# Column-first copies of the query tiles, made by GpSimd, as the operand of the column logits

## The chip, the cores and the metric

The kernel runs on the 8 cores of one Trainium2 chip. Cores 0 to 3 work on the first image of the batch and cores 4 to 7 on the second; each core writes a quarter of the channels. There is no exchange between cores. The metric is the device time of the slowest core, in microseconds (us), and the time of a kernel is the median of its runs.

## The reference

```
x = x + attention(gn(x))        # this part is touched
x = x + spectral_mlp(gn(x))

qkv  = x.reshape(B, S, 768) @ qkv_w + qkv_b          # B=2, S=48*48=2304
attn = (q * scale) @ k.T                             # 12 heads of 64
rel_h = einsum('bhwc,hkc->bhwk', r_q, Rh)            # row logits
rel_w = einsum('bhwc,wkc->bhwk', r_q, Rw)            # column logits
attn = softmax(attn + rel_h[..., :, None] + rel_w[..., None, :])
out  = (attn @ v) @ proj_w + proj_b
```

For each query at (h, w), the row logits take a table that depends on its row h, and the column logits a table that depends on its column w. In one matmul of the row logits all queries of one image row share a weight, in one of the column logits all queries of one image column do.

## The kernel before

The program has three stages: `prepare` (group norm, the products for q, k and v, the relative logits, the first pair's maxima), `attend` (scores, softmax, weighted sum and projection for six pairs of heads) and `mix` (the spectral layer). The change touches `prepare` alone.

Every engine has an instruction queue of its own, written out by hand and executed in order; semaphores tie the queues together. TensorE runs the products in the order of `PRODUCTS`: the tiles q0 and k0 in turns (10 products), then q1 to q5, then k1 to k5, five products a tile (four of 480 queries and one of 384). A product is 18 matmuls, three passes over six channel tiles; x and the weights are split into a high and a low part for this (`split_x`, `split_w`, on VectorE). `bias` on ScalarE moves each product out of PSUM, for a query tile into `row[:, o % 2]`, which holds the 2304 queries of pair `o` row by row, 128 channels (two heads of 64) on the partitions. `split_qk` on VectorE splits it, and SyncE stores it.

The relative logits of pair `o` ride inside the products of a later tile (i = o + 2): `rel_groups` hands out six groups per pair, g0 to g2 for the rows and g3 to g5 for the columns, and `relate(o, g)` issues one group between two matmuls of a product. g0, g1, g2 and g3 lie in the second to the fifth product of the tile, g4 and g5 in the first product of the next. A group is 32 matmuls (16 rows or columns by two heads) of 64x48 fp32, recorded as 64 matmuls. They write one of three banks, `rel_bank(n)`, and group n waits until group n - 3 was split (`rel_lo`). ScalarE rounds a group (`round_rel`, line 891), VectorE makes the low part (`split_rel`, line 999), and SyncE stores it; the columns are stored once per pair, in three pieces, and ScalarE waits for these stores (`w_stored`) before it rounds g3 of the next pair. For a row the moving operand is `q[:, r]`, 48 neighbouring fp32 values; for a column it is `q[:, :, r]`, 48 values that lie 48 values apart.

The splits of the weights for the third tile, q1, are made by VectorE right after `split_qk` of the last q0 product (`if n == PRODUCT_AT[0, QC - 1]: split_w(2)`), and TensorE waits for them (`pe.wait_ge(w_split, i + 1)`) ahead of the first product of q1. `xn` holds three normalised pieces of x on their way from ScalarE to `split_x`. GpSimd issues two small loads at the start of this stage and has nothing else in it.

Of the kernel before, what the change touches and what calls it, by code (L numbers as in the profile page):

```python
# [19 lines left out]
P = 128  # L20
CORES = 8
BATCHES, H, W, C = 2, 48, 48, 768
SHARES = CORES // BATCHES
CO = C // SHARES
S = H * W
# [405 lines left out]
def prepare(nc, x_d, qkv_w, qk_bias, qkv_b, ident_d, ind_d, indT_d, rev_d, hot_max_d,  # L431
            hot_d, shared, qHL, kHL, vD, relH, relW, maxD):

    with ExitStack() as ctx:
# [30 lines left out]

        with ExitStack() as early:
            sb = tensor_in(early, "left")
            xn = sb("xn", [P, NXN, QMAX])
            row = sb("q_row", [P, 2, S])
            w_hl = sb("column_split", [P, 2, S], F32R)  # L470
            h_hl = sb("row_split", [P, NHB, 2, RQ * W], F32R)
        sb = tensor_in(ctx, "left")
        wv = sb("wv_split", [P, VHALVES, 2, CT, VN], F32R)
        wvraw = sb("wv_raw", [P, CT, VN])
# [28 lines left out]
        w_split = sem("w_split_done")  # L503
        product = sem("product")
        biased = sem("biased")
        hi_set = sem("qk_hi")
        lo_set = sem("qk_lo")
        hl_stored = [sem(f"qk_stored{i}") for i in range(NHL)]
# [60 lines left out]
        with nc.Block() as block:  # L569
# [129 lines left out]
            @block.gpsimd  # L699
            def _(pool):  # L700
                for s in range(2):

                    pool.dma_start(rev[s * D:(s + 1) * D], rev_d).then_inc(rev_loaded, 16)

            @block.tensor
            def _(pe):
# [25 lines left out]
                def relate(o, g):  # L732

                    n = o * RGROUPS + g
                    if g == 0:
                        if o == 0:
                            pe.wait_ge(rev_loaded, 32)

                        pe.wait_ge(biased, PRODUCT_AT[o and o + 1, QC - 1] + 1)
                    if n >= NGB:  # L740

                        pe.wait_ge(rel_lo, n - NGB + 1)
                    axis, first = g // RG, g % RG * RQ
                    for u in range(RQ):
                        r = first + u
                        for s in range(2):

                            head = slice(s * D, (s + 1) * D)
                            q = row[head, o % 2].rearrange("p (h w) -> p h w", w=W)
                            mm = nc.tensor.matmul(rel_bank(n)[head, u // RB, u % RB * W:(u % RB + 1) * W],  # L750
                                                  rev[head, axis, H - 1 - r:H - 1 - r + D],
                                                  q[:, r] if axis == 0 else q[:, :, r], start=True, stop=True)
                    mm.then_inc(rel_product, 1)

                def product_part(n, cts, groups):
# [1494 lines left out]
```

## Time and profile before

| what | us |
| --- | --- |
| median of 3 runs | 1934.59 |
| lowest and highest run | 1929.09 and 1938.75 |
| profiled execution: span from first to last instruction, slowest core (core 1) | 1919.3 |
| profiled execution: spans of the eight cores | 1901.9 to 1919.3 |
| TensorE busy in the span | 1826.3 (95%) |
| VectorE busy | 1421.5 (74%) |
| ScalarE busy | 719.7 (38%) |
| GpSimd busy | 228.6 (12%) |

The profiled execution has no time of its own beside its span; the median of the timed runs lies 15.3 us above that span, the three runs 9.8 to 19.4 us above it. The engine names in the rows are PE (TensorE), PEld (its weight loads), DVE (VectorE), ACT (ScalarE), POOL (GpSimd) and SP (SyncE). Times in a timeline count from the first instruction. The products that carry the relative logits run from 94.7 to about 298 us, which is a ninth of the span.

### The profile page before, as it was taken

To read this page: it belongs to the slowest core of one execution; us is meant where nothing else is said; L and a number is where in the kernel's file an instruction comes from. 1 tells how busy PE (TensorE), PEld (TensorE's weight loads), DVE (VectorE), ACT (ScalarE), POOL (GpSimd) and SP (SyncE) were. 2 spreads that over 40 slices of the span, in tenths; PEclk is the share of its full clock that TensorE was granted. 3 is DMA by queue.
4 is the path that set the end of the run, shared out by engine and by line. 5 is a ranking of instruction groups with operands and counts; after the bars stand their busy time and mean duration, and the time that the engine had idled before them with its cause. 6 is when DMAs were issued, how large, how long until landed. Compare 5 with 4: busy or idle time off the path is not lost. (4 is left out here: it accounts for less than half of the span.)

```text
span 1919.3 us, 29231 instructions; the slowest of 8 cores (1901.9 to 1919.3 us)
## 1 busy us (share of the span) xinstructions
PE 1826.3 (95%) x10734; PEld 1268.9 (66%) x10734; DVE 1421.5 (74%) x1684; ACT 719.7 (38%) x1364; POOL 228.6 (12%) x383
## 2 busy tenths in 40 slices
PE   4899999989989999999999999999999999999987
PEld 3788888889955565565656566556566664565667
DVE  6733434469868898899979988999889996665633
ACT  1423222100034344444444444444444444554431
POOL 0000000000011112111221212122211111111000
PEclk9899999989999999999999999999999999999988
DMA  6356576735355636444553447354644437532103
GB/s 189 100 170 190 157 211 178 197 87 149 102 125 124 139 93 161 106 115 102 120 135 97 112 100 174 83 125 101 139 114 122 97 85 171 125 84 66 45 20 114
DMA packets 189749, 236.23 MB, mean 123 GB/s; under 512 B 28359, under 2 KB 172639, under 8 KB 189307
## 3 DMA queue, kind: packets, MB, share of 16 engines
q1 hardware_dynamic: 155889, 187.77, 38.1%
q0 software_dynamic: 15104, 34.48, 7.0%
q10 hardware_dynamic: 18615, 12.12, 2.4%
q8 instruction: 86, 1.41, 0.3%
q14 instruction: 55, 0.45, 0.1%
HBM read 166.00 MB, written 68.27 MB: 122 GB/s over the span
## 5 line engine op out<-in xcount | busy, mean ns | idle before, releaser
L1656 ACT ACTIVATE attend_prob<-attend_s 128x480 f32<-128x480 f32 (+1 forms) x1080 | 540.0, 553 | 630.1 <-PE attend_s L1575 623.9
L1698 DVE TENSOR_REDUCE attend_part_max<-attend_guest 128x1 f32<-128x768 f32 x540 | 507.5, 950 | 111.6 <-PE attend_guest L1464 110.5
L1730 DVE TENSOR_TENSOR attend_prob_sum<-attend_prob_sum,attend_prob 128x960 f32<-128x960 f32 (+1 forms) x480 | 541.0, 1127 | 31.5 <-ACT attend_prob L1656 28.2
L1543 PE MATMUL attend_sum<-attend_prob,space 128*64 128x480 f32 (+1 forms) x2160 | 479.7, 565 | 0.0
L1574 PE MATMUL attend_s<-space 128*128 128x480 f32 (+1 forms) x1080 | 416.8, 386 | 32.4 <-DMA space<-row_logits_scratch 18.0
L1575 PE MATMUL attend_s<-space 113*128 113x480 f32 x864 | 330.7, 383 | 0.0
L1464 PEld LDWEIGHTS attend_guest<-ka,qa 128*128 128x128 f32 x1080 | 183.9, 190 | 177.7 <-issue 104.4
L1464 PE MATMUL attend_guest<-ka,qa 128*128 128x384 f32 x1080 | 298.7, 364 | 0.0
L1543 PEld LDWEIGHTS attend_sum<-attend_prob,space 128*64 128x64 f32 x2160 | 134.3, 137 | 220.3 <-issue 138.1
L1574 PEld LDWEIGHTS attend_s<-space 128*128 128x128 f32 x1080 | 204.4, 189 | 105.0 <-issue 38.3
L764 PE MATMUL prepare_product<-space,prepare_w_split 128*128 128x480 f32 (+1 forms) x1008 | 231.3, 386 | 7.8 <-DVE space L970 4.2
L764 PEld LDWEIGHTS prepare_product<-space,prepare_w_split 128*128 128x128 f32 x1008 | 189.4, 194 | 38.1 <-DVE space L970 4.5
L1575 PEld LDWEIGHTS attend_s<-space 113*128 113x128 f32 x864 | 164.3, 190 | 12.7
L829 PE MATMUL prepare_product<-prepare_wv_split,space 128*128 128x384 f32 x648 | 134.3, 342 | 4.3 <-DVE prepare_v_out L1070 3.5
L829 PEld LDWEIGHTS prepare_product<-prepare_wv_split,space 128*128 128x128 f32 x648 | 116.9, 190 | 5.0 <-issue 4.9
L1044 DVE TENSOR_REDUCE prepare_part_max<-prepare_guest 128x1 f32<-128x768 f32 x108 | 101.4, 957 | 19.1 <-PE prepare_guest L799 15.3
L750 PEld LDWEIGHTS prepare_guest<-prepare_q_row,prepare_rel_tables 64*64 64x64 f32 x2304 | 83.4, 141 | 11.6 <-issue 11.6
L750 PE MATMUL prepare_guest<-prepare_q_row,prepare_rel_tables 64*64 64x48 f32 x2304 | 89.0, 239 | 0.0
L999 DVE TENSOR_TENSOR prepare_column_split<-prepare_guest,prepare_column_split 128x768 fp32r<-128x768 f32 x18 | 27.9, 1553 | 62.3 <-ACT prepare_column_split L891 62.3
L1575 PE MATMUL attend_s<-attend_q_block_last,space 113*128 113x384 f32 x216 | 72.9, 338 | 0.0
L1318 POOL MEMSET attend_ones<- 128x64 f32 x1 | 0.2, 151 | 534.0 <-POOLq L569 534.0
L1656 ACT ACT_TABLE_LOAD x1 | 1.3, 1283 | 163.6 <-PEq L569 163.6
(150 smaller groups left out, 1214.2 us busy)
## 6 DMA issues: line engine op xcount, KB each, us to landing
space<-k_split_scratch SPq DMA_DIRECT2D x108, 192.0 KB, 4.4
space<-row_logits_scratch SPq DMA_DIRECT2D x600, 30.0 KB
space<-q_split_scratch SPq DMA_DIRECT2D x48, 360.0 KB
q_split_scratch<-prepare_qk_split SPq DMA_DIRECT2D x24, 480.0 KB, 4.8
k_split_scratch<-prepare_qk_split SPq DMA_DIRECT2D x48, 240.0 KB, 4.2
space<-q_split_scratch SPq DMA_DIRECT2D x48, 240.0 KB
row_logits_scratch<-prepare_row_split SPq DMA_DIRECT2D x36, 288.0 KB, 4.6
column_logits_scratch<-prepare_column_split SPq DMA_DIRECT2D x36, 288.0 KB, 4.8
```

Of the source, the lines that this page charges most:

```text
L750: mm = nc.tensor.matmul(rel_bank(n)[head, u // RB, u % RB * W:(u % RB + 1) * W], rev[head, axis, H - 1 - r:H - 1 - r + D], q[:, r] if axis ...
L764: mm = nc.tensor.matmul(product_bank(n)[:, 0:QN[c]], whl[:, i % 2, wp, ct], by_rows(xp[ct])[:, Q0[c] // W:Q0[c] // W + ROWS[c]], start=k = ...
L829: mm = nc.tensor.matmul(psP[m % 2][:, 0:VN], xp[ct][:, t // KI, t % KI * P:(t % KI + 1) * P], wv[:, vh, wp, ct], start=k == 0, stop=k == 3 ...
L999: nc.vector.tensor_tensor(rel_split(o, g, 1), rel_logits(o, g), rel_split(o, g, 0).bitcast(F32), ALU.subtract).then_inc(rel_lo, 1)
L1044: nc.vector.tensor_reduce(part_max[:, half, s * GU + t, j:j + 1], bank[:, :, 0:HN], mybir.AxisListType.XY, ALU.max).then_inc(guest_read, 1)
L1464: mm = nc.tensor.matmul(psG[g][:, i, 0:HN], qa[s][:, t * P:(t + 1) * P], ka[:, s, j * GK + i * HN:j * GK + (i + 1) * HN], start=True, stop ...
L1543: mm = nc.tensor.matmul(psO[s * D:(s + 1) * D, 0:QN[c]], v[:, v_tile(t), s * D:(s + 1) * D], prob[:, (n * SLOTS + m) % NPB, s, 0:QN[c]], s ...
L1574: nc.tensor.matmul(out, k0[:, s, keys], q0[:, s, cols], start=True, stop=False)
L1575: nc.tensor.matmul(out, k1[:, s, keys], q1[c][:, s, j], start=False, stop=True).then_inc(scores, 1)
L1656: nc.scalar.activation(prob[:, (n * SLOTS + m) % NPB, s, 0:QN[c]], psS[(2 * m + s) % NSB][:, 0:QN[c]], ACT.Exp).then_inc(exped, 1)
L1698: nc.vector.tensor_reduce(part_max[:, half, t, j:j + 1], psG[g][:, :, 0:HN], mybir.AxisListType.XY, ALU.max).then_inc(guest_read, 1)
L1730: nc.vector.tensor_tensor(sums, sums, prob[:, buf, :, 0:QN[c]], ALU.add).then_inc(added, 1)
```

## The change

A buffer `col` of 2304 fp32 values a partition is added; `xn`, whose work is over by then, becomes a view of its first 1440. GpSimd gets six copies, one a pair: it waits until the pair's query tile is complete (and, for the first, until x is split; for the others, until the last column group of the pair before was issued and done), reads `row[:, o % 2]` column by column and writes `col` without gaps. TensorE waits for `col_set` ahead of g3 of each pair, and the column groups read 48 neighbouring values of `col` instead of 48 spread values of `row`.

```diff
-            xn = sb("xn", [P, NXN, QMAX])
+            col = sb("q_columns", [P, S])
...
+        xn = col[:, 0:NXN * QMAX].rearrange("p (n q) -> p n q", n=NXN)
...
+                pool.wait_ge(x_set, 2 * len(X_ORDER))
+                for o in range(PAIRS):
+                    pool.wait_ge(biased, PRODUCT_AT[o and o + 1, QC - 1] + 1)
+                    if o >= 1:
+                        pool.wait_ge(rel_product, o * RGROUPS)
+                    nc.gpsimd.tensor_copy(col.rearrange("p (w h) -> p w h", h=H),
+                                          row[:, o % 2].rearrange("p (h w) -> p w h", w=W)).then_inc(col_set, 1)
...
                     axis, first = g // RG, g % RG * RQ
+                    if g == RG:
+                        pe.wait_ge(col_set, o + 1)
...
-                            q = row[head, o % 2].rearrange("p (h w) -> p h w", w=W)
+                            q = row[head, o % 2] if axis == 0 else col[head]
                             mm = nc.tensor.matmul(rel_bank(n)[head, u // RB, u % RB * W:(u % RB + 1) * W],
                                                   rev[head, axis, H - 1 - r:H - 1 - r + D],
-                                                  q[:, r] if axis == 0 else q[:, :, r], start=True, stop=True)
+                                                  q[:, r * W:(r + 1) * W], start=True, stop=True)
```

GpSimd's queue from the start of `prepare` to the start of `attend`, before the change. `prepare_rel_tables` are the tables of the relative logits, and the waits of a row stand in brackets.

```order
L699 UNCONDITIONAL_BRANCH [waits barrier_Pool_Activation_PE_DVE_SP_gather]
L703 DMA prepare_rel_tables<-in_rev 64x222 x2
L569 UNCONDITIONAL_BRANCH
L1316 UNCONDITIONAL_BRANCH [waits barrier_Pool_Activation_PE_DVE_SP_gather]
L1318 MEMSET attend_ones 128x64
```

The same stretch of GpSimd's queue with the change; `prepare_q_columns` is `col` and `prepare_q_row` is `row`.

```order
L701 UNCONDITIONAL_BRANCH [waits barrier_Pool_Activation_PE_DVE_SP_gather]
L705 DMA prepare_rel_tables<-in_rev 64x222 x2
L712 COPY prepare_q_columns<-prepare_q_row 128x2304 [waits prepare_biased,prepare_x_set]
L712 COPY prepare_q_columns<-prepare_q_row 128x2304 [waits prepare_rel_product,prepare_biased] x5
L571 UNCONDITIONAL_BRANCH
```

Six copies now stand where GpSimd had nothing to do; nothing is queued behind them but the end of the stage.

TensorE's queue at the end of tile q1 and the start of q2, before: the last row group of pair 0 is ahead of this, and the groups at lines 750 are its g3 and g4 (`prepare_guest` are the banks of the groups).

```order
L764 MATMUL prepare_product<-space,prepare_w_split 128x384 [waits prepare_biased]
L764 MATMUL prepare_product<-space,prepare_w_split 128x384 x8
L750 MATMUL prepare_guest<-prepare_q_row,prepare_rel_tables 64x48 [waits prepare_rel_lo]
L750 MATMUL prepare_guest<-prepare_q_row,prepare_rel_tables 64x48 x31
L764 MATMUL prepare_product<-space,prepare_w_split 128x384 x9
L764 MATMUL prepare_product<-space,prepare_w_split 128x480 [waits prepare_biased,prepare_w_split_done]
L764 MATMUL prepare_product<-space,prepare_w_split 128x480 x5
L750 MATMUL prepare_guest<-prepare_q_row,prepare_rel_tables 64x48 [waits prepare_rel_lo]
```

The same place with the change.

```order
L776 MATMUL prepare_product<-space,prepare_w_split 128x384 [waits prepare_biased]
L776 MATMUL prepare_product<-space,prepare_w_split 128x384 x8
L762 MATMUL prepare_guest<-prepare_q_columns,prepare_rel_tables 64x48 [waits prepare_col_set,prepare_rel_lo]
L762 MATMUL prepare_guest<-prepare_q_columns,prepare_rel_tables 64x48 x31
L776 MATMUL prepare_product<-space,prepare_w_split 128x384 x9
L776 MATMUL prepare_product<-space,prepare_w_split 128x480 [waits prepare_biased,prepare_w_split_done]
L776 MATMUL prepare_product<-space,prepare_w_split 128x480 x5
L762 MATMUL prepare_guest<-prepare_q_columns,prepare_rel_tables 64x48 [waits prepare_rel_lo]
```

No matmul has moved; the operand of the column groups is another, and g3 waits for `col_set` too. The queues of VectorE, ScalarE and SyncE hold the same instructions in the same order.

## Rows read from the trace of the kernel before

**Rows 1.** The page's head.

```profile
span 1919.3 us, 29231 instructions; the slowest of 8 cores (1901.9 to 1919.3 us)
```

**Rows 2.** Timeline of TensorE, 107 to 129 us: start, length, line, operation, count.

```profile
107.01 2.07 PE L750 MATMUL prepare_guest<-prepare_q_row,prepare_rel_tables 64*64 64x48 f32 x64
109.01 3.85 PE L764 MATMUL prepare_product<-space,prepare_w_split 128*128 128x480 f32 x18
112.79 2.88 PE L750 MATMUL prepare_guest<-prepare_q_row,prepare_rel_tables 64*64 64x48 f32 x64
115.59 3.16 PE L764 MATMUL prepare_product<-space,prepare_w_split 128*128 128x384 f32 x15
...
125.80 3.55 PE L764 MATMUL prepare_product<-space,prepare_w_split 128*128 128x480 f32 x15
```

**Rows 3.** Groups by form: count, busy us, mean ns, idle before and its releasers.

```profile
L750 PE MATMUL prepare_guest<-prepare_q_row,prepare_rel_tables 64*64 64x48 f32 x2304 | 89.0, 239 | 0.0
```

**Rows 4.** Timeline of all engines, 85 to 89 us, around the first copy.

```profile
85.57 0.58 ACT L878 ACTIVATE prepare_q_row<-prepare_product,prepare_qk_bias 128x384 f32<-128x384 f32 x1 [2.50 <-PE prepare_product L764]
86.18 0.36 DVE L988 TENSOR_SCALAR prepare_qk_split<-prepare_q_row 128x384 fp32r<-128x384 f32 x1 [1.73 <-ACT prepare_q_row L878]
86.58 0.56 DVE L991 SCALAR_TENSOR_TENSOR prepare_qk_split<-prepare_q_row,prepare_qk_split 128x384 fp32r<-128x384 f32 x1
87.05 0.55 DVE L918 CAST prepare_w_split<-prepare_w_raw 128x768 fp32r<-128x768 f32 x1
87.64 0.96 DVE L920 TENSOR_TENSOR prepare_w_split<-prepare_w_raw,prepare_w_split 128x768 fp32r<-128x768 f32 x1
88.65 5.75 PEld L764 LDWEIGHTS prepare_product<-space,prepare_w_split 128*128 128x128 f32 x27 [0.28 <-DVE prepare_w_split L920]
```

**Rows 5.** GpSimd's adds by form, and timeline at 1634 us with VectorE's usual time.

```profile
L1365 POOL TENSOR_TENSOR attend_o<-attend_o,attend_inverse 128x384 f32<-128x384 f32 x5 | 5.3, 1055 | 5.5 <-DMA attend_inverse<-inverse_scratch 5.4
L1432 POOL TENSOR_TENSOR attend_x<-attend_x,attend_proj_bias 96x768 f32<-96x768 f32 x6 | 11.0, 1837 | 28.1 <-DMA attend_x<-in_x_own 28.0
...
1634.44 1.81 POOL L1432 TENSOR_TENSOR attend_x<-attend_x,attend_proj_bias 96x768 f32<-96x768 f32 x1 [10.62 <-DMA attend_x<-in_x_own]
1634.64 2.63 DVE L1730 TENSOR_TENSOR attend_prob_sum<-attend_prob_sum,attend_prob 128x960 f32<-128x960 f32 x1 [1.67 <-ACT attend_prob L1656]
...
L1730 DVE TENSOR_TENSOR attend_prob_sum<-attend_prob_sum,attend_prob 128x960 f32<-128x960 f32 x384 | 446.4, 1162 | 27.6 <-ACT attend_prob L1656 25.8
```

**Rows 6.** TensorE after a wait: timeline, then windows (busy, count, granted clock, DMA).

```profile
72.60 22.21 PE L764 MATMUL prepare_product<-space,prepare_w_split 128*128 128x480 f32 x99 [3.55 <-ACT prepare_q_row L878]
...
73.00:74.00 1.00, 1.00 (x6) 0.84 0.00 0
74.00:75.00 1.00, 1.00 (x4) 0.50 0.00 0
76.00:77.00 1.00, 1.00 (x4) 0.50 0.56 211
77.00:78.00 1.00, 1.00 (x6) 0.95 1.01 339
```

**Rows 7.** Groups by form, 60 to 300 us: ScalarE's rounding of columns and rows.

```profile
L891 ACT ACTIVATE prepare_column_split<-prepare_guest 128x768 fp32r<-128x768 f32 x18 | 27.5, 1530 | 61.1 <-PE prepare_guest L750 53.1 <-DMA column_logits_scratch<-prepare_column_split 8.0
L891 ACT ACTIVATE prepare_row_split<-prepare_guest 128x768 fp32r<-128x768 f32 x18 | 14.6, 812 | 59.7 <-PE prepare_guest L750 59.7
```

**Rows 8.** Timelines around a column group: VectorE behind g5, ScalarE and TensorE at g3.

```profile
128.97 0.41 DVE L988 TENSOR_SCALAR prepare_qk_split<-prepare_q_row 128x480 fp32r<-128x480 f32 x1
...
150.13 3.16 PE L764 MATMUL prepare_product<-space,prepare_w_split 128*128 128x384 f32 x15
152.02 0.59 ACT L878 ACTIVATE prepare_q_row<-prepare_product,prepare_qk_bias 128x384 f32<-128x384 f32 x1 [0.21 <-PE prepare_product L764]
160.34 3.55 PE L764 MATMUL prepare_product<-space,prepare_w_split 128*128 128x480 f32 x15
254.16 1.54 ACT L891 ACTIVATE prepare_column_split<-prepare_guest 128x768 fp32r<-128x768 f32 x1 [4.03 <-DMA column_logits_scratch<-prepare_column_split]
```

More of the change, by code:

```diff
@@ L505, in prepare @@
         biased = sem("biased")
+        col_set = sem("col_set")
         hi_set = sem("qk_hi")
```

## The prediction

> **What bounds the kernel now.** I read the page first, then TensorE's timeline in the stretch that the change touches, then who waits for whom there. The span is 1919.3 us on the slowest core [rows 1]. From 107 to 129 us TensorE goes from group to product to group with no gap that another engine makes: each row starts where the work of the one ahead ends [rows 2]. So in this stretch TensorE sets the pace, and what its instructions get shorter by comes off the end, unless something else becomes late. The next thing the reader should see is that this is not true eight microseconds earlier: at 88.65 us TensorE's weight load has just waited 0.28 us for the low part of the weights of tile q1, which VectorE made last in a chain of four instructions, and the matmuls run on without a gap [rows 4]. The slack of that chain is nothing.
>
> **What the column groups gain.** A row group takes from 107.01 to 109.01 us, that is 2.00 us for 64 recorded matmuls; a column group takes from 112.79 to 115.59, that is 2.80 us, with the same instruction, shape, weights' shape and bank size [rows 2]. The only difference is the moving operand: 48 neighbours against 48 values that lie 192 bytes apart. With the change both read neighbours, so I give the column group the row group's 2.00 us. There are 2304 records in 36 groups [rows 3], half of them column groups: 18 x 0.80 = 14.4 us. The bounds are 0 (the operand is not the cause) and these 14.4 us (a column group does not get faster than a row group).
>
> **What a copy costs GpSimd.** The trace has no copy by GpSimd. The nearest rows are its adds: 384 columns in 1055 ns, 768 in 1837 ns [rows 5]. That is 782 ns for 384 columns, 2.04 ns a column, and 0.27 us to start. The copy has 2304 columns: one input fewer than an add, but read with a step. At the add's rate it takes 0.27 + 4.70 = 5.0 us. From below: if the second input is half of the add, 0.27 + 2.35 = 2.6 us. From above: ScalarE's rounding of a regrouped column group takes 1530 ns against 812 for a row group, 1.88 times as long [rows 7]; with this factor the copy takes 0.27 + 8.84 = 9.1 us. I take 5.0, as the missing input and the step pull in opposite ways.
>
> **What the copy does to VectorE.** At 1634.44 us GpSimd starts an add of 1.81 us; VectorE starts an add of two SBUF operands 0.20 us later, and it takes 2.63 us instead of its usual 1.16 [rows 5]. The excess of 1.47 us is nearly the 1.61 us that GpSimd's add still had to go: VectorE stood still until GpSimd was done. The Trainium skill says the same of the shared port pair (SBUF — State Buffer, section "Who interferes with whom"): whoever issues first holds it for the whole instruction, against VectorE's instructions with two SBUF inputs and against its fast copies, and the trace agrees with the 2.63 us.
>
> The first copy starts when the last piece of q0 is in `row`, at 85.57 + 0.58 = 86.15 us, the same event that starts VectorE's chain: 86.18 (the high part of q0), 86.58 (its low part, two SBUF inputs), 87.05 (the high part of the weights), 87.64 (their low part, two SBUF inputs, done at 88.60) [rows 4]. I expect the first of the four to get through and GpSimd to take its turn at about 86.5. Then the other three, which take 88.60 - 86.58 = 2.0 us, start when the copy is done, at 91.5. The low part of the weights is late by the length of the copy, 5.0 us, and TensorE, which has no slack there, waits for it. The bounds of this term are 0 (GpSimd finds no gap in the chain and comes last) and 9.1 us.
>
> After a wait of 3.55 us at 72.60, TensorE ran at full clock for about a microsecond and then at half of it: the granted clock is 0.84 in 73 to 74 us, 0.50 in the three windows up to 77, and 0.95 in the one after [rows 6]. That makes 0.3 + 3 + 0.1 = 3.4 us at 1.2 GHz instead of 2.4, so up to 1.7 us lost, half of it. A wait of 5 us should bring such a stretch too, and perhaps part of a second. I take 2.0 us; the bounds are 0 (too short a wait) and 3.4 (two stretches).
>
> **What else moves, at nothing.** The copies of pairs 1 to 5 start when g5 of the pair before is done, near 125.80 us [rows 2], and their first reader, g3, is due when the group that starts 21.5 us later does (its product goes on at 150.13, 2.80 us after it [rows 8]). The copy lies inside that. It also holds up VectorE, which at 128.97 wants to split a query piece [rows 8]: with a copy to 130.8 that is 1.8 us late, and the stores of the columns behind it in SyncE's queue too. Those stores already came last once: ScalarE rounded a g3 at 254.16 when they had landed [rows 8]. What hangs on it is ScalarE's next instruction, the bias that starts at 152.02 and ends at 152.61; TensorE reads its result when it is 6 matmuls past 160.34, near 161.8 [rows 8]. Ahead of that lie two column groups that now take 1.6 us less, so the slack is 161.8 - 1.6 - 152.6 = 7.6 us; it covers the 1.8, and 1.1 for the shorter g3 and the lateness already there. The slack is used up when VectorE is 6.5 us late, at a copy of 9.6 us. The wait for `col_set` is met long before. Later stages follow TensorE and shift as a whole.
>
> **The sum.** 14.4 - 5.0 - 2.0 = 7.4 us, so a span of 1911.9. The profiled execution shows no time beside its span; the median of the runs shown lies 15.3 us above it. With the same distance the time is 1934.6 - 7.4 = 1927.2 us, 0.38% less. A measurement of this kernel can tell about 0.5% from no change, 9.7 us.
>
> **The rivals.**
> *The first copy costs nothing or little* (0.30). GpSimd finds no gap in VectorE's chain, or the copy takes 2.6 us and its wait brings no half clock. Then 11.8 to 14.4 us are gained: 1920 to 1923 us. For it: the gaps inside the chain are at most some 0.04 us, and the trace shows no GpSimd instruction asking for its turn inside so close a chain. Against it: both start on one event, and the copy needs only one of three gaps.
> *The step costs the copy half as much again* (0.12). Then it takes 0.27 + 1.5 x 4.70 = 7.3 us, the clock costs 2 to 3.4, and 14.4 - 7.3 - 2.7 = 4.4 us are left: 1930 us. For it: ScalarE's 1530 against 812 ns; against it: a copy has one input. The Trainium skill has this rule (GPSIMD Engine Reference, section "Performance pitfalls for Q7 kernels": about 2.9 cycles an element instead of 1.9 where the step is over 8 bytes); no row here shows it.
> *The copy is so long that the kernel gets slower* (0.08). Past 9.6 us each of the five later copies also delays TensorE, by the excess: VectorE's split, SyncE's column stores, ScalarE's g3 and the bias behind it. With 3.4 us for the clock the sum is T + 3.4 + 5 (T - 9.6) against 14.4, even at T = 9.8. At T = 12 it is 27.4 against 14.4: 13 us slower, 1948 us. Against it: no row shows GpSimd at over 2.75 ns a column (1055 for 384), which makes 6.3 us of 2304.
> *The columns don't get faster* (0.05). The step of the operand is not what the 0.80 us are for; then only the 7.0 us of loss stay: 1942 us. Against it: nothing else differs between the two kinds of group.
>
> **How the numbers follow.** The forecast itself has 0.45 and its own range is 1924 to 1932, from copies of 3.5 to 6.5 us and the spread of the runs. The predicted time is 1927 us. For 8 in 10 the range goes down into the first rival and up to the fourth: 1917 to 1938. Faster by over 0.5%: all but a little of the first rival, and the shortest copies of the forecast, 0.34. Slower by over 0.5%: the third rival and a piece of the fourth, 0.08. Within 0.5%: 0.58.
>
> **What the changed profile would show.** The column groups' rows should start 2.0 us ahead of the product's next row, and each pair should be 2.4 us shorter. Six copies by GpSimd at about 86.3 us and behind each g5, 5 us each. Around 88 us VectorE's low part of q0 or a cast should last as long as the copy, TensorE should wait some 5 us for the weights of q1, and windows of half clock should follow. If TensorE shows no wait there, the first rival is right. If waits for `col_set` or for ScalarE's bias show once a pair, the third is. I would be wrong altogether if a stall appears in the stage of the values or later that grows by what was saved here.

## The result, and the profile after

| | before | after |
| --- | --- | --- |
| median of the runs beside each other, us | 1936.08 (20 runs) | 1926.04 (20 runs) |
| ratio of the two, 95% interval | | 0.9955 (0.9942 to 0.9968) |
| profiled execution: span of the slowest core, us | 1919.3 | 1921.6 |
| profiled execution: its own time, us | none | 1923.64 |

The changed kernel takes 0.45% less, 8.7 us (6.2 to 11.2), which is within the 0.5% that I called no change that can be told; the forecast was 7.4 us less. A few executions in which a die was disturbed are in the medians and not in the ratio, so the ratio is the better number.

The two profiled spans tell the opposite, 2.3 us more. The next view says why: the head of the page after, and two rows of its spans and mean granted TensorE clocks by core.

```profile
span 1921.6 us, 29249 instructions; the slowest of 8 cores (1896.7 to 1921.6 us)
```

```profile
core 5: 1921.6 us, clock 0.969
core 6: 1896.7 us, clock 0.982
```

In the execution of before that I predicted from, all eight cores had a mean clock of 0.982 to 0.987. Here six cores have 0.967 to 0.970; they were granted 0.81 of full clock for some 162 us, from 82 us on (from 61 us on on cores 2 and 3), broken only by stretches of half clock behind a wait. That begins before the first copy, and an execution of the unchanged kernel shows it too (experiments). Cores 6 and 7 were not touched by it. So the page's core 5 mustn't be held against the page of before: the comparison that is fair for the change is core 6 after with core 6 before, and only in this stage. As a whole core 6 went from 1911.7 to 1896.7 us, 15.0 less, but 8.5 of that lie in `attend`, where nothing was changed (from its first matmul of `attend_s` to its last of `attend_sum` 1269.2 us before, 1260.7 after); a second trace of the unchanged kernel (experiments) has 1260.1 there on the same core.

**The column groups.** Core 6 after, TensorE's timeline around the last row group and the first column group of pair 0 (start, length, line, operation, count), answering to [rows 2].

```profile
102.35 2.07 PE L762 MATMUL prepare_guest<-prepare_q_row,prepare_rel_tables 64*64 64x48 f32 x64
...
114.63 2.07 PE L762 MATMUL prepare_guest<-prepare_q_row,prepare_rel_tables 64*64 64x48 f32 x64
116.62 3.85 PE L776 MATMUL prepare_product<-space,prepare_w_split 128*128 128x480 f32 x18
120.40 2.07 PE L762 MATMUL prepare_guest<-prepare_q_columns,prepare_rel_tables 64*64 64x48 f32 x64
122.40 3.18 PE L776 MATMUL prepare_product<-space,prepare_w_split 128*128 128x384 f32 x15
```

The column group goes from 120.40 to 122.40, 2.00 us, exactly a row group. Over all 36 groups, from the first matmul of the first row group to the last of the last column group, core 6 takes 291.5 - 102.4 = 189.1 us after, where it took 203.6 before (next row: all matmuls of the groups, count, duration ns least/median/most, first and last start): the 14.4 us of the sum are there.

```profile
L750 PE MATMUL prepare_guest<-prepare_q_row,prepare_rel_tables x2304: 218/255/274, 94.6 to 298.2; 64*64 64x48 f32 x192
```

**The first copy.** Core 5 after, all engines at the first copy, answering to [rows 4].

```profile
85.77 0.58 ACT L890 ACTIVATE prepare_q_row<-prepare_product,prepare_qk_bias 128x384 f32<-128x384 f32 x1 [2.88 <-PE prepare_product L776]
86.39 0.36 DVE L1000 TENSOR_SCALAR prepare_qk_split<-prepare_q_row 128x384 fp32r<-128x384 f32 x1 [2.12 <-ACT prepare_q_row L890]
86.50 4.31 POOL L712 COPY prepare_q_columns<-prepare_q_row 128x2304 f32<-128x2304 f32 x1 [84.01 <-ACT prepare_q_row L890]
86.78 4.45 DVE L1003 SCALAR_TENSOR_TENSOR prepare_qk_split<-prepare_q_row,prepare_qk_split 128x384 fp32r<-128x384 f32 x1
91.16 0.55 DVE L930 CAST prepare_w_split<-prepare_w_raw 128x768 fp32r<-128x768 f32 x1
91.74 0.96 DVE L932 TENSOR_TENSOR prepare_w_split<-prepare_w_raw,prepare_w_split 128x768 fp32r<-128x768 f32 x1
92.75 7.51 PE L776 MATMUL prepare_product<-space,prepare_w_split 128*128 128x480 f32 x24 [3.48 <-DVE prepare_w_split L932]
```

Read it as a collision. Both engines are released by ScalarE's bias. VectorE's first instruction goes as before (0.36 us). GpSimd's copy starts 0.11 us behind it, and VectorE's second instruction, which has two inputs in SBUF, starts 0.28 us behind the copy and takes 4.45 us instead of the 0.56 of [rows 4]: it ends 0.42 us after the copy. The next two run at their old lengths, 3.9 us late, and TensorE waits for the last of them. The wait is 3.48 us here, where the lower clock keeps TensorE busy longer ahead of it, and 3.83 on core 6 at full clock. All six copies are in one row of the groups by form: 4.42 us each, where I had 5.0.

```profile
L712 POOL COPY prepare_q_columns<-prepare_q_row 128x2304 f32<-128x2304 f32 x6 | 26.5, 4422 | 249.9 <-PE prepare_guest L762 165.9 <-ACT prepare_q_row L890 84.0
```

**The later copies.** Waits of core 6 after, from 94 to 300 us (who waited for whom: us in total, times, longest).

```profile
ACT prepare_column_split L903 <- DMA column_logits_scratch<-prepare_column_split: 24.6, 5, 5.7
...
PE prepare_product L776 <- DVE prepare_w_split L932: 3.8, 1, 3.8
```

ScalarE now waits for the column stores ahead of g3 in all five later pairs, 24.6 us in total where it was 8.0 [rows 7]. TensorE's only wait for another engine's work in these 206 us is the 3.8 of the first copy. So ScalarE's new idle time, at most 5.7 us at a time, costs nothing here.

### The profile page after: what moved, and what is told of

It is laid out like the page before. It is cut to its first block and busy times, and to the rows that moved or that the text cites. A ratio compares the mean times of both kernels' runs of the same rounds, so it can differ in the third digit from the quotient of the medians.

```text
span 1921.6 us, 29249 instructions; the slowest of 8 cores (1896.7 to 1921.6 us)
## 1 busy us (share of the span) xinstructions
PE 1827.2 (95%) x10734; PEld 1272.8 (66%) x10734; DVE 1432.4 (75%) x1684; ACT 722.0 (38%) x1364; POOL 253.2 (13%) x389
## 5 line engine op out<-in xcount | busy, mean ns | idle before, releaser
L1586 PE MATMUL attend_s<-space 128*128 128x480 f32 (+1 forms) x1080 | 417.3, 386 | 30.0 <-DMA space<-row_logits_scratch 14.4
L776 PE MATMUL prepare_product<-space,prepare_w_split 128*128 128x480 f32 (+1 forms) x1008 | 242.9, 401 | 11.3 <-DVE space L982 4.2
L776 PEld LDWEIGHTS prepare_product<-space,prepare_w_split 128*128 128x128 f32 x1008 | 201.3, 206 | 39.6 <-DVE space L982 4.5
L1056 DVE TENSOR_REDUCE prepare_part_max<-prepare_guest 128x1 f32<-128x768 f32 x108 | 101.5, 957 | 18.6 <-PE prepare_guest L811 14.9
L712 POOL COPY prepare_q_columns<-prepare_q_row 128x2304 f32<-128x2304 f32 x6 | 26.5, 4422 | 249.9 <-PE prepare_guest L762 165.9
L811 PE MATMUL prepare_guest<-ka,qa 128*128 128x384 f32 x216 | 56.6, 343 | 2.4 <-DVE ka L1048 2.4
L360 POOL DMA_DIRECT2D qa<-column_logits_scratch x60 | 29.9, 498 | 175.7 <-PE attend_guest L1476 170.4
```

What stands on the lines that cost most here:

```text
L360: eng.dma_start(self.qa[s].bitcast(F32)[D + H:P], self.relW[n, s, 0].rearrange("(j k) q -> j k q", j=KG)[j, :, half * HALF:(half + 1) * HA ...
L776: mm = nc.tensor.matmul(product_bank(n)[:, 0:QN[c]], whl[:, i % 2, wp, ct], by_rows(xp[ct])[:, Q0[c] // W:Q0[c] // W + ROWS[c]], start=k = ...
L811: mm = nc.tensor.matmul(guest_bank(("unit", u))[:, i, 0:HN], qa[s][:, at:at + P], ka[:, s, j * GK + i * HN:j * GK + (i + 1) * HN], start=T ...
L1056: nc.vector.tensor_reduce(part_max[:, half, s * GU + t, j:j + 1], bank[:, :, 0:HN], mybir.AxisListType.XY, ALU.max).then_inc(guest_read, 1)
L1586: nc.tensor.matmul(out, k0[:, s, keys], q0[:, s, cols], start=True, stop=False)
```

## The experiments

The theory: the stage gains 14.4 us from its columns and loses the one-off wait behind the first copy, wait and clock together. The rivals left were that the copies disturb more than that, once a pair; that the copy as such, not its place, is what costs; and that the 15.3 us between span and median hide something else.

**The first copy one step later.** GpSimd waits until the weights of q1 are split, so that VectorE's chain is through.

```diff
                 for o in range(PAIRS):
                     pool.wait_ge(biased, PRODUCT_AT[o and o + 1, QC - 1] + 1)
+                    if o == 0:
+                        pool.wait_ge(w_split, 3)
```

> The changed kernel, with one more wait: GpSimd's first copy starts only when VectorE has split the weights of q1, so it no longer stands between VectorE and the weights. Theory (the first copy holds VectorE's chain, and TensorE waits and then runs at half clock): the 3.5 us wait of TensorE for the weights near 93 us is gone, and the time falls by another 5 to 6 us, to about 1920 us, or 14 us below the kernel before. Rival (the wait is only moved, or what was gained here is lost again behind the stage): the time stays within 2 us of the changed kernel.

Measured: 0.9911 of before (0.9877 to 0.9946), median 1920.93 us. TensorE has no wait for the weights of q1 on any core. The same kernel was run again on another chip, together with the changed kernel, and there the two are best compared.

> The kernel with the first copy behind the weights' split, once more, on the same chip as the changed kernel, so that the two can be set side by side. Theory: 4 to 6 us below the changed kernel (its wait of 3.5 to 3.8 us and some 2 us of half clock), about 0.7 to 0.75% below the kernel before. Rival (the first median was a lucky one): no more than 2 us below the changed kernel.

> The changed kernel once more, beside the one with the late first copy. Theory: 0.4 to 0.5% below the kernel before. Rival: the same as with the late first copy.

Measured there: the late copy 0.9911 (0.9892 to 0.9930), median 1904.46 us; the changed kernel 0.9950 (0.9931 to 0.9968), median 1910.35. The intervals lie apart, and the medians are 5.9 us apart. On that chip all cores of both profiles kept full clock in this stage, so one core can be followed in both. First the changed kernel on core 3, TensorE from its older wait, for ScalarE, to the first row group, and windows of it (busy, count, granted clock, DMA share, GB/s); then the late copy on core 3.

```profile
73.08 16.06 PE L776 MATMUL prepare_product<-space,prepare_w_split 128*128 128x480 f32 x72 [3.55 <-ACT prepare_q_row L890]
92.97 7.72 PE L776 MATMUL prepare_product<-space,prepare_w_split 128*128 128x480 f32 x27 [3.83 <-DVE prepare_w_split L932]
100.62 2.07 PE L762 MATMUL prepare_guest<-prepare_q_row,prepare_rel_tables 64*64 64x48 f32 x64
```

```profile
93.00:94.00 1.00, 1.00 (x5) 1.00 0.75 272
94.00:95.00 1.00, 1.00 (x5) 0.64 0.09 27
95.00:96.00 1.00, 1.00 (x4) 0.50 1.00 290
96.00:97.00 1.00, 1.00 (x4) 0.50 0.26 77
97.00:98.00 1.00, 1.00 (x5) 0.65 0.00 0
```

```profile
72.92 22.26 PE L778 MATMUL prepare_product<-space,prepare_w_split 128*128 128x480 f32 x99 [3.57 <-ACT prepare_q_row L892]
95.11 2.07 PE L764 MATMUL prepare_guest<-prepare_q_row,prepare_rel_tables 64*64 64x48 f32 x64
```

The same 99 matmuls lie between the older wait and the first row group: 100.62 - 73.08 = 27.54 us with the early copy, 95.11 - 72.92 = 22.19 with the late one. The one-off cost is the difference, 5.35 us: 3.83 of wait, and 1.5 for the stretch in which the granted clock is 0.64, 0.50, 0.50 and 0.65. It is nearly all of the 5.9 us between the medians. (The 22.19 us hold a stretch of half clock too, behind the older wait, and so do the 27.54.) How did the late copy find room? On core 7 of that run it starts at 87.95, one step behind the chain, and the instruction that it now holds up is a split of a k piece, behind which TensorE has no wait on that core:

```profile
86.82 0.96 DVE L934 TENSOR_TENSOR prepare_w_split<-prepare_w_raw,prepare_w_split 128x768 fp32r<-128x768 f32 x1
...
87.95 4.32 POOL L714 COPY prepare_q_columns<-prepare_q_row 128x2304 f32<-128x2304 f32 x1 [85.45 <-DVE prepare_w_split L934]
...
89.10 3.58 DVE L1008 TENSOR_TENSOR prepare_qk_split<-prepare_k_row,prepare_qk_split 128x384 fp32r<-128x384 f32 x1
```

**The copies alone, and the neighbours alone.** Two kernels take the change apart. In the one the copies are made and waited for, but the columns read `row` with the step as before. In the other there is no copy, and all groups read 48 neighbours of `row`, so the column logits are those of the wrong queries.

```diff
# copies alone, against the changed kernel
-                            q = row[head, o % 2] if axis == 0 else col[head]
+                            q = row[head, o % 2].rearrange("p (h w) -> p h w", w=W)
...
-                                                  q[:, r * W:(r + 1) * W], start=True, stop=True)
+                                                  q[:, r] if axis == 0 else q[:, :, r], start=True, stop=True)
# neighbours alone, against the kernel before
-                            q = row[head, o % 2].rearrange("p (h w) -> p h w", w=W)
+                            q = row[head, o % 2]
...
-                                                  q[:, r] if axis == 0 else q[:, :, r], start=True, stop=True)
+                                                  q[:, r * W:(r + 1) * W], start=True, stop=True)
```

> The copies and the wait for them are kept, but the column groups read the query tile with a step of 48 values as before: the cost of the copies alone. Theory: slower than the kernel before by 5 to 7 us (TensorE's wait for the weights of q1 and the half clock behind it), column groups at 2.8 us, no wait once a pair. Rival (the later copies cost too): 10 us slower or more, with a wait of TensorE in each pair.

> No copies at all: the column groups read 48 neighbouring values of the query tile as the row groups do, so the column logits are those of the wrong queries; nothing else differs from the kernel before. This is the gain of the operand alone. Theory: column groups take 2.0 us instead of 2.8 where TensorE's granted clock is 1.00, 14.4 us faster than the kernel before in an execution with that clock. In executions in which a pair of cores has a granted clock of 0.81 in this stage, a row group takes 2.29 us, and the theory of a step that is bound by the memory, not by the clock, expects a column group of before to stay at 2.8, so a gain of only 18 x 0.5 = 9 us there. Rival (everything scales with the clock): the same 14.4 us or more in every execution.

Measured: copies alone 1.0045 (1.0009 to 1.0080), slower; neighbours alone 0.9949 (0.9921 to 0.9977). One row for the loss: copies alone, core 6, TensorE after the wait.

```profile
91.98 7.75 PE L776 MATMUL prepare_product<-space,prepare_w_split 128*128 128x480 f32 x27 [3.83 <-DVE prepare_w_split L932]
```

The same wait of 3.83 us as in the changed kernel, so it belongs to the copy and not to what reads it. How long the 36 groups and the products among them take stands in the rows of all matmuls of the groups. In this order: copies alone core 6, neighbours alone core 6, copies alone core 0, neighbours alone core 0.

```profile
L762 PE MATMUL prepare_guest<-prepare_q_row,prepare_rel_tables x2304: 218/255/275, 99.7 to 303.4; 64*64 64x48 f32 x192
```

```profile
L750 PE MATMUL prepare_guest<-prepare_q_row,prepare_rel_tables x2304: 218/218/253, 95.8 to 284.9; 64*64 64x48 f32 x192
```

```profile
L762 PE MATMUL prepare_guest<-prepare_q_row,prepare_rel_tables x2304: 218/257/285, 100.8 to 317.2; 64*64 64x48 f32 x192
```

```profile
L750 PE MATMUL prepare_guest<-prepare_q_row,prepare_rel_tables x2304: 218/234/272, 95.5 to 301.4; 64*64 64x48 f32 x192
```

On core 6, at full clock: 203.7 with copies and steps, 189.1 with neither. The later copies add nothing (203.7 against 203.6 of before), and the operand accounts for all 14.5. On core 0, which in both runs was granted 0.81 up to about 242 us: 216.4 against 205.9, only 10.5. As times, copies alone (+0.45%) and neighbours alone (-0.51%) add up to about nothing where the whole change gives -0.45%; the intervals of the two are 0.35% and 0.28% to a side, so on this chip the sum is shown by the stage and not by the totals.

**The kernel before, once more.** Unchanged, to see its clocks beside the others.

> The kernel before once more, unchanged, for its trace and its spread. The trace of before shows a granted clock of 1.00 from 94 to 298 us on all eight cores, the changed kernel's 0.81 on six cores from 82 to 240 us. Theory (the 0.81 comes in the kernel before too, and is no effect of the change): some of its cores show a mean granted clock near 0.97 instead of 0.985, and where they do, a column group of before takes about as long as at full clock (2.8 us) and a row group 2.3. Rival (the change brings the 0.81): no core of the kernel before shows it.

Measured: 0.9997 (0.9964 to 1.0030). Spans and clocks of two cores, and the matmuls of core 0's groups:

```profile
core 0: 1929.3 us, clock 0.955
core 4: 1911.0 us, clock 0.986
```

```profile
L750 PE MATMUL prepare_guest<-prepare_q_row,prepare_rel_tables x2304: 218/257/285, 95.3 to 311.7; 64*64 64x48 f32 x192
```

Core 0's timeline from its last row group of pair 0 on, then its clock over 107 to 129 us (busy, count, clock, DMA share, GB/s):

```profile
109.14 2.35 PE L750 MATMUL prepare_guest<-prepare_q_row,prepare_rel_tables 64*64 64x48 f32 x64
111.42 4.28 PE L764 MATMUL prepare_product<-space,prepare_w_split 128*128 128x480 f32 x18
115.63 2.88 PE L750 MATMUL prepare_guest<-prepare_q_row,prepare_rel_tables 64*64 64x48 f32 x64
118.44 3.54 PE L764 MATMUL prepare_product<-space,prepare_w_split 128*128 128x384 f32 x15
```

```profile
107.00:129.00 22.00, 22.00 (x302) 0.81 0.39 118
```

The unchanged kernel has the 0.81 too, on six cores, and on core 0 its 36 groups take 216.4 us instead of 203.6. It also shows why the gain shrinks: at 0.81 the row group takes 111.42 - 109.14 = 2.28 us instead of 2.00, but the column group with the step stays at 118.44 - 115.63 = 2.81. So the step's price isn't paid in TensorE's clock, and a column group gains 0.53 us while the 0.81 lasts and 0.80 outside it. With some 14 of the 18 groups inside it that makes the 10.5.

**How large a step costs.** The columns of pairs 0 to 5 read 48 values with steps of 2, 4, 8, 16, 32 and 1 values instead of 48.

```diff
+STEPS = [2, 4, 8, 16, 32, 1]
...
-                                                  q[:, r] if axis == 0 else q[:, :, r], start=True, stop=True)
+                                                  q[:, r * W:(r + 1) * W] if axis == 0 or STEPS[o] == 1 else
+                                                  q[:, 0:H * STEPS[o]].rearrange("p (h w) -> p h w", w=STEPS[o])[:, :, r % STEPS[o]],
+                                                  start=True, stop=True)
```

> The kernel before with another step of the column groups' operand in each pair, so the column logits are those of the wrong queries: 2, 4, 8, 16, 32 values in pairs 0 to 4 and 1 in pair 5, instead of 48. This is the price of a step. Theory (what costs is that each value lies in another line of the memory): steps of 1 take 2.0 us a group, steps of 8 and more the full 2.8, and 2 and 4 lie between or at one of the two. Rival (only large steps cost, or the cost grows with the step): 8 and 16 are still near 2.0. Where the granted clock is 0.81, groups at a step of 1 take 2.3 us.

Measured on core 0, a group of step 2, of step 4 and of step 8, each with the row behind it:

```profile
113.64 2.07 PE L751 MATMUL prepare_guest<-prepare_q_row,prepare_rel_tables 64*64 64x48 f32 x64
115.64 3.18 PE L767 MATMUL prepare_product<-space,prepare_w_split 128*128 128x384 f32 x15
...
145.77 3.00 PE L751 MATMUL prepare_guest<-prepare_q_row,prepare_rel_tables 64*64 64x48 f32 x64
148.71 1.50 PE L767 MATMUL prepare_product<-space,prepare_w_split 128*128 128x384 f32 x7
...
180.74 3.06 PE L751 MATMUL prepare_guest<-prepare_q_row,prepare_rel_tables 64*64 64x48 f32 x64
183.73 3.17 PE L767 MATMUL prepare_product<-space,prepare_w_split 128*128 128x384 f32 x15
```

2.00 us at steps of 1 and 2 values, 2.94 at 4, 2.99 at 8, 2.82 at 16 and 32, 2.80 at the kernel's 48. The price is a cliff between a step of 8 and one of 16 bytes, not a slope; the rival (only large steps cost) is out. Why 4 and 8 are a little dearer than 16 and more stays open. The kernel was run for its trace; its time wasn't compared.

**Does the wait grow with the copy?** Two kernels. In the first GpSimd adds the row to itself instead of copying it, to make the instruction longer.

```diff
-                    nc.gpsimd.tensor_copy(col.rearrange("p (w h) -> p w h", h=H),
-                                          row[:, o % 2].rearrange("p (h w) -> p w h", w=W)).then_inc(col_set, 1)
+                    spread = row[:, o % 2].rearrange("p (h w) -> p w h", w=W)
+                    nc.gpsimd.tensor_tensor(col.rearrange("p (w h) -> p w h", h=H), spread, spread, ALU.add
+                                            ).then_inc(col_set, 1)
```

> The changed kernel, with an add of two reads of the query tile in place of each copy (so the column logits come out doubled): the same steps and size, two inputs instead of one, so a longer GpSimd instruction. Theory (VectorE's chain stands still for the whole of GpSimd's first instruction): if the add takes T us instead of the copy's 4.3, TensorE's wait for the weights of q1 is T - 0.5 instead of 3.5 to 3.8; at T = 7 it is 6.5 us, and the time is 3 to 4 us above the changed kernel's. The later adds stay hidden up to 9.6 us. Rival (the wait comes from contention in general and does not grow with the length): TensorE waits 3.5 to 4 us as before.

Measured: 0.9943 (0.9921 to 0.9964), as the changed kernel on that chip, since the add is no longer than the copy:

```profile
85.05 4.32 POOL L713 TENSOR_TENSOR prepare_q_columns<-prepare_q_row 128x2304 f32<-128x2304 f32 x1 [82.56 <-ACT prepare_q_row L891]
```

It didn't change the length, so it said nothing on whether the wait grows with it. The second kernel did: copies of pairs 0 and 3 without any step, of 1 and 4 with the step on what is read, of 2 and 5 with the step on what is written.

```diff
+                    flat, tall = row[:, o % 2], row[:, o % 2].rearrange("p (h w) -> p w h", w=W)
+                    dst, src = ((col[:], flat), (col.rearrange("p (w h) -> p w h", h=H), tall),
+                                (col.rearrange("p (h w) -> p w h", w=W), flat.rearrange("p (w h) -> p w h", h=H)))[o % 3]
+                    nc.gpsimd.tensor_copy(dst, src).then_inc(col_set, 1)
```

> The changed kernel, with three forms of the copy in turn: without any step (pairs 0 and 3), read with a step and written without (pairs 1 and 4, the changed kernel's), read without and written with a step (pairs 2 and 5); so the column logits of four pairs are those of the wrong queries. It prices the step for GpSimd. Rival 2 of the prediction (a read with a step costs half as much again): 4.4 us with the stepped read and 2.9 without any step. Theory (the rate of the adds, 1.9 to 2.0 ns a column, is GpSimd's own and the step costs nothing): 4.3 to 4.4 us in all three forms.

Measured, core 5: the copies of pairs 0, 1 and 2, and TensorE's wait behind the first.

```profile
86.43 2.21 POOL L715 COPY prepare_q_columns<-prepare_q_row 128x2304 f32<-128x2304 f32 x1 [83.94 <-ACT prepare_q_row L892]
...
127.07 4.41 POOL L715 COPY prepare_q_columns<-prepare_q_row 128x2304 f32<-128x2304 f32 x1 [38.44 <-PE prepare_guest L764]
...
159.21 4.46 POOL L715 COPY prepare_q_columns<-prepare_q_row 128x2304 f32<-128x2304 f32 x1 [27.72 <-PE prepare_guest L764]
```

```profile
PE prepare_product L778 <- DVE prepare_w_split L934: 1.7, 1, 1.7
```

Its one execution took 1907.15 us, too few for a ratio. My expectation of one length for all six missed: the step doubles a copy, on either side. With it the open question is settled: a first copy of 2.21 us brings a wait of 1.7 to 1.8 us, one of 4.3 a wait of 3.8. Both are the copy's length less about half a microsecond. Behind the shorter wait seven of eight cores showed no half-clock stretch; core 5, shown here, had one of 3.4 us.

**Where do the later copies stop being free?** Each copy of pairs 1 to 5 is made three times in a row, on top of the late first copy; TensorE waits for the first of the three only.

```diff
+                    for k in range(3 if o else 1):
+                        if k:
+                            pool.wait_ge(col_set, (o - 1) * 3 + 1 + k)
+                        nc.gpsimd.tensor_copy(...).then_inc(col_set, 1)
...
-                        pe.wait_ge(col_set, o + 1)
+                        pe.wait_ge(col_set, 3 * o + 1)
```

> The kernel with the late first copy, and each of the five later copies made three times over, each after the one before it: 13 us of GpSimd a pair instead of 4.4. Theory (the later copies have room: VectorE's split behind g5 gets its turn between two copies, at most some 9 us after the first began, and TensorE's slack behind ScalarE's bias is 7.6 us): no wait of TensorE once a pair, the time as with the late first copy, 0.9% below the kernel before. Rival (GpSimd's use of the port costs VectorE, and TensorE through it, in each pair): 1 us or more a pair, 5 to 25 us above the kernel with the late first copy.

Measured: 1.0021 of before (0.9999 to 1.0043), where the late copy without this has 0.9911: 1.1% dearer, some 21 us. My own expectation missed and the rival's held. Core 1, one set of copies, then waits from 94 to 300 us:

```profile
155.79 13.28 POOL L717 COPY prepare_q_columns<-prepare_q_row 128x2304 f32<-128x2304 f32 x3 [18.89 <-ACT prepare_q_row L895]
```

```profile
ACT prepare_column_split L908 <- DMA column_logits_scratch<-prepare_column_split: 34.6, 4, 9.8
...
PE prepare_guest L767 <- DVE prepare_column_split L1016: 4.6, 3, 2.2
PE prepare_product L781 <- ACT prepare_q_row L895: 4.3, 2, 3.0
```

The waits are those of the chain of the prediction's third rival: with GpSimd busy for 13.3 us VectorE's splits come late, SyncE's column stores behind them, ScalarE's g3 (waits up to 9.8 us), the bias behind g3 in ScalarE's queue, and then TensorE, 4.3 us for the bias. The 4.6 us for the columns' low parts are a second path, which the prediction did not have: a group can't start before VectorE has split the one three ahead of it. On this core the 36 groups took 299.7 - 94.7 = 205.0 us instead of 189.1; 8.9 of the 15.9 are these waits, the rest is not split up here, though half-clock stretches follow them (a row group of 3.09 us at 197.72 in that trace, where it is 2.07). The place from which it decides was put at 9.6 us; the runs bound it between 4.4 (free) and 13.3 us, and the 13.3 are three instructions, between which VectorE can have a turn, not one.

## Why the prediction came out as it did

The predicted time, 1927 us, the range and the likeliest case (within 0.5%) hold: 8.7 us measured, 7.4 forecast. The mechanism holds as well, a gain in the columns and one loss behind the first copy. That the number is as close as it is has some luck in it: the loss was put too high (7.0 us, measured 5.4), the gain too high for every core with a clock of 0.81, and the step from span to time rested on a wrong reason.

- **18 x 0.80 = 14.4 us from the columns**: shown at full clock, to a tenth (203.6 to 189.1; neighbours alone gives the same 189.1). What I left out is that it depends on the clock: 10.5 us on a core with the 0.81, since the stepped group isn't timed by TensorE's clock. The rival that columns don't get faster is out.
- **The copy at 5.0 us**: 4.3 to 4.4. The two effects that I let cancel do so nearly, by larger amounts: without the step 2.2 us, which is close to the lower bound of 2.6, and the step doubles it. The reason of the second rival (the step costs extra) was therefore true, and more than it said, but the rate it started from was too high. The Trainium skill's rule (GPSIMD Engine Reference, "Performance pitfalls for Q7 kernels", 1.9 to 2.9 cycles where the step is over 8 bytes) puts the step at half as much again; for this copy the runs say 2.0 times (4.41 against 2.21).
- **The wait of 5.0 us, the copy's whole length**: 3.83. This is the term that was most mis-sized. 0.7 of the 1.2 is the shorter copy (4.31 us). The other half microsecond is a step of the reckoning: the copy's record starts 0.28 us ahead of VectorE's second instruction, so that much of it lay where VectorE had nothing to lose, and the second needed 0.42 us behind the copy, not 0.56. The mechanism, second instruction held until the copy ends, TensorE late by it, is as put down, and the first rival (the copy finds no gap) is out. Whether the copy needs a gap isn't shown: its record starts while VectorE's first instruction still runs, 0.25 us before that ends. The rival's other half, a copy of 2.6 us that brings no half clock, is what the copy without a step nearly does: 2.21 us, and half clock on one core of eight.
- **2.0 us for half clock**: 1.5 on the core followed above, with 2.3 on core 6 of the changed kernel's first trace, where the half clock lasted 6.8 us: 28.26 us from the end of the older wait to the first row group, against 22.14 on core 1 of the kernel before (72.60 to 94.74), less 3.83.
- **Later copies at nothing**: held, with the waits where I put them (ScalarE's g3 behind the stores) and none on TensorE.
- **The sum**: at full clock 14.4 - 3.8 - 1.5 = 9.1 us instead of 7.4. The traces of core 3 at full clock give the same, from the end of the older wait to the last column group: 296.1 - 70.43 = 225.7 us before, 289.8 - 73.08 = 216.7 with the change, 284.3 - 72.92 = 211.4 with the late first copy, so 9.0 and 14.3 us less. The time fell by 9.6 us (0.32% to 0.69%) on the chip whose profiled cores stayed at full clock, and by the 8.7 of the result.
- **"The median lies 15.3 us above the span"**: it doesn't; this step failed in kind. Only 2.0 us lie around a span (1923.64 less 1921.6). The execution that I read had full clock on all cores in this stage; where 0.81 is granted the stage takes 216.4 us instead of 203.5, and 12.9 + 2.0 is 14.9 of the 15.3. The times on record bear it out: on the second chip the eight executions of the unchanged kernel beside the late copy in which every core had a mean clock of 0.981 or more took 1917.7 to 1924.8 us, median 1920.3, which is the 1919.3 of the span and little more. Since I applied the same distance to both kernels it cancelled but for what a core with the 0.81 gains less: 6.2 us instead of the 9.0, from the end of the older wait to the last column group (312.8 - 72.75 = 240.05 on core 3 of the unchanged kernel, 306.3 - 72.41 = 233.89 on core 5 after). The time of a kernel is that of its slowest core, which of the two it has differs from execution to execution, and `attend` adds its own spread, so the 8.7 can't be put together from these to a microsecond.
- **Two slips** without consequence: 88.65 us lies 18 us ahead of 107, not eight, and the later copies' slack is used up at 9.7 us, not 9.6.

What stays open: the late copy's 17 us on either chip (10 to 24, and 14 to 21) are more than the 14.3 that its stage shows. The intervals hold 14.3. The rest would have to lie behind the relative logits, where nothing was changed and where `attend` alone differs by 3 to 11 us on one and the same core between the two traces of the unchanged kernel (cores 2 to 7, in both directions). Nothing here tells a further gain from that spread.

## What to carry to other kernels

Before an idle GpSimd is given a long instruction, look for VectorE's two-input instructions at the moment of its start, and at who waits for the chain they stand in; one semaphore wait that starts the copy a step later was worth 5.9 us here. The version with the late first copy is the fastest of those that compute the right logits, 0.9911 of before on both chips. And before a span is tied to a median, compare the cores' mean clocks: an offset between the two can be a slower stage, not launch time.

## What the hardware showed that I had not expected

- **A granted clock of 0.81**, beside the half clock after waits: in this stage, for about 162 us from its beginning to its end (stretches of half clock inside it counted in), on cores in pairs (0 and 1, 2 and 3, and so on), in the profile of the changed kernel and in all four of the first chip, and in none of the second's. The unchanged kernel has it like the changed ones. The product between the last row group and the first column group of pair 0 takes 4.28 us under it, 3.85 at full clock. On cores 0 and 1 of the unchanged kernel it came back at 419 us for some 145 us more. What brings it is open.
- **The step of the moving operand in fp32 is free at 8 bytes and costs 40 to 50% at 16 and more** (2.00 against 2.80 to 2.99 us for 64 recorded matmuls of 64x48; 12 bytes wasn't run), and the dearer form doesn't get slower at 0.81 (2.81 us). The Trainium skill (SBUF — State Buffer, the note on SBUF "cachelines") has lines of 16 bytes of which at least two accesses in a row must hit the same one for full bandwidth. The trace agrees: a step of 8 bytes leaves two values in a line and is free, one of 16 leaves one and isn't. The same note of the Trainium skill reads it as four fp32 that can be stepped for free; for this operand a step of four took 2.94 us, and the measurement decides.
- **GpSimd's copy of 2304 fp32 values a partition takes 2.2 us, and 4.4 with a step on either side**; an add whose inputs have the step takes no longer, 4.32 us.
